# Node updates of a four-layer graph network: transfers in two parts, and a copy and a matmul group moved in the last layer

**Profile.** One profiled execution on the slowest core, in us unless ns is written; L12 is line 12 of the kernel. 1 busy time (PEld: TensorE's weight loads), 2 busy tenths in 40 slices (PEclk: granted clock), 3 DMA queues, 4 the chain that ended last, 5 costly groups with the idle time before them and its releaser, 6 DMA issues. The chain is left out here.

```text
span 2939.7 us, 28245 instructions
## 1 busy us (share of the span) xinstructions
PE 1858.5 (63%) x5728; PEld 924.0 (31%) x5728; DVE 2027.2 (69%) x3762; ACT 848.9 (29%) x1465; POOL 1728.9 (59%) x2163
## 2 busy tenths in 40 slices
PE   2469999995666611165542111777776598898885
PEld 2334444444444400022211110333333233333332
DVE  6857767666888789655557787656555477777763
ACT  0000000001211222245520122333333366655553
POOL 1077777765555472277722221777775777777764
PEclk9889999996777755577765555888989699999997
DMA  2034444442112111111114201121221444444441
GB/s 62 11 95 131 119 120 132 113 115 58 47 46 51 25 46 54 46 25 25 25 34 135 75 20 32 40 62 56 61 57 56 121 123 130 125 131 124 132 127 38
DMA packets 136578, 222.47 MB, mean 76 GB/s; under 512 B 40207, under 2 KB 61590, under 8 KB 135671
## 3 DMA queue, kind: packets, MB, share of 16 engines
q1 hardware_dynamic: 94160, 183.85, 20.5%
q0 software_dynamic: 38400, 37.35, 6.6%
q10 hardware_dynamic: 3958, 0.63, 0.1%
HBM read 176.83 MB, written 66.66 MB: 83 GB/s over the span
## 5 line engine op out<-in xcount | busy, mean ns | idle before, releaser
L1124 POOL DMA_INDIRECT G<-ta,ST x400 | 393.1, 983 | 313.1 <-issue 113.7
L1129 PE MATMUL ps<-ident,H 128*128 128x128 f32 x500 | 115.3, 373 | 490.3 <-DVE H L894 490.3
L1013 PE MATMUL ps<-big,W0S 128*128 128x512 f32 x800 | 353.9, 596 | 7.6 <-DVE big L1053 7.6
L878 ACT ACTIVATE SQ<-XC 128x512 f32<-128x512 f32 x200 | 125.9, 630 | 663.5 <-DVE XC L873 547.5
L2116 POOL DMA_INDIRECT XD<-tb,ST x200 | 243.5, 1218 | 76.9 <-issue 59.4
L2127 POOL DMA_INDIRECT out_dram<-XG,SCT x200 | 227.6, 1138 | 101.5 <-issue 53.3
L951 POOL DMA_INDIRECT G<-in_x_dram,ST x200 | 192.5, 963 | 158.1 <-ACT ST L918 98.1
L1129 PEld LDWEIGHTS ps<-ident,H 128*128 128x128 f32 x500 | 76.8, 187 | 555.5 <-DVE H L894 542.1
L959 POOL DMA_INDIRECT XG<-in_x_dram,ST x200 | 190.4, 952 | 61.0 <-issue 61.0
L1013 PEld LDWEIGHTS ps<-big,W0S 128*128 128x128 f32 x800 | 149.2, 191 | 177.8 <-issue 169.8
L882 DVE TENSOR_REDUCE SM<-SQ 128x8 f32<-128x512 f32 x200 | 136.2, 681 | 68.7 <-ACT SQ L878 66.9
(11 more groups left out here) (435 smaller groups left out, 4581.7 us busy)
## 6 DMA issues: line engine op xcount, KB each, us to landing
ta<-XD SPq DMA_DIRECT2D x50, 256.0 KB
W0S<-ew_d SPq DMA_DIRECT2D x25, 512.0 KB
TY<-rcnt_d SPq DMA_DIRECT2D x25, 512.0 KB
ta<-in_x_dram SPq DMA_DIRECT2D x25, 500.0 KB
tb<-in_x_dram SPq DMA_DIRECT2D x25, 500.0 KB
G<-in_x_dram SPq DMA_DIRECT2D x50, 250.0 KB
out_dram<-XG SPq DMA_DIRECT2D x50, 250.0 KB
FL<-same_prev_d SPq DMA_DIRECT2D x150, 64.0 KB, 2.5
```

Source lines behind the costliest of these rows:

```text
L1013: ins = nc.tensor.matmul(PS[2 + 2 * h + m][:], W0S[:, g, 2 * m:2 * m + 2, :].rearrange("p l o -> p (l o)"), MASKED[h][g], start=(g == 0), ...
L1124: nc.gpsimd.indirect_dma_start(G[k][:, c, :], None, table, bass.IndirectOffsetOnAxis(ap=ST[k][:, 0, c:c + 1], axis=0)).then_inc(sem(f"{nam ...
L1129: ins = nc.tensor.transpose(out[:, j * P:(j + 1) * P], hrow(k, j), ident[:])
```

**Timings so far.**

| | us |
|---|---|
| time, median of 3 runs | 2938.72 (2937.49 to 2941.65) |
| the profiled execution, its own time | 2941.37 |
| span of its trace | 2939.7 |

**Task.**

```python
h = jnp.maximum(_layernorm(x, axis=-1), 0.0)
x = x + _L3_gnn_ref(h, edge_attr_4, ...)

def _L3_gnn_ref(x, edge_attr, ...):        # x is h here
    m = x @ W
    xi, xj, ea = ew * m[dst], ew * m[src], ew * (edge_attr[:, :3] @ We + be)
    h = concatenate([xi, xj, ea]) @ Wpre + bpre            # one row for each edge
    # mean, standard deviation, minimum and maximum of h over the edges of each target
    agg = concatenate([mean, mn, mx, std])
    o2 = agg * (logd / avg_log)
    out = concatenate([m, agg, o2, o2 * (avg_log / logd)]) @ Wpost + bpost
    gi, gh = out @ Wih + bih, x @ Whh + bhh
    r, z = sigmoid(ir + hr), sigmoid(iz + hz)
    n = tanh(i_n + r * h_n)
    return (1.0 - z) * n + z * x
```

**Modification.** In the all-nodes stage each load and each store becomes two DMAs, of 112 and of 13 partitions, and the waits count both. In the last layer the copy of the targets' indices goes from GpSimd to ScalarE, which makes it behind the table load of the same pair, with the wait for the rows written two pairs before. TensorE does the matmuls that finish a pair's totals ahead of the turn back of the pair before, and VectorE does the scaling that they need ahead of the next pair's scan of sums.

```diff
--- before.py
+++ after.py
@@ -1822,6 +1822,7 @@
 
         DP = 125
         DW = 4 * DP
+        PARTS = (slice(0, 112), slice(112, DP))
         CYCLE = 8
         DROUNDS = (UNITS - 10) // CYCLE
         assert UNITS == CYCLE * DROUNDS + 10
@@ -1855,12 +1856,14 @@
             @block.sync
             def _(sp):
                 def load(i, k):
-                    sp.dma_start(G[k][0:DP].rearrange("p c d -> p (c d)"), x_u[:, bass.ds(i, 1), :].rearrange("p a c -> p (a c)")).then_inc(sem(f"d landed {k}"), 16)
+                    for q in PARTS:
+                        sp.dma_start(G[k][q].rearrange("p c d -> p (c d)"), x_u[q, bass.ds(i, 1), :].rearrange("p a c -> p (a c)")).then_inc(sem(f"d landed {k}"), 16)
 
                 def store(i, k):
                     sp.wait_ge(sem("d o"), i + 1)
                     sp.sem_inc(sem("d sp turn"), 1)
-                    sp.dma_start(out_u[:, bass.ds(i, 1), :].rearrange("p a c -> p (a c)"), OD[k].rearrange("p c d -> p (c d)")).then_inc(sem(f"d written {k}"), 16)
+                    for q in PARTS:
+                        sp.dma_start(out_u[q, bass.ds(i, 1), :].rearrange("p a c -> p (a c)"), OD[k][q].rearrange("p c d -> p (c d)")).then_inc(sem(f"d written {k}"), 16)
                 load(0, 0)
                 load(1, 1)
                 for i in range(2, 8):
@@ -1878,12 +1881,12 @@
                 store(UNITS - 2, 0)
                 store(UNITS - 1, 1)
                 for k in range(2):
-                    sp.wait_ge(sem(f"d written {k}"), 16 * (UNITS // 2))
+                    sp.wait_ge(sem(f"d written {k}"), 32 * (UNITS // 2))
 
             @block.gpsimd
             def _(pool):
                 def biased(i, n, j):
-                    pool.wait_ge(sem(f"d landed {j % 2}"), 16 * n + 16)
+                    pool.wait_ge(sem(f"d landed {j % 2}"), 32 * n + 32)
                     if not (isinstance(i, int) and i < 8):
                         pool.wait_ge(sem("d o"), i - 7)
                     pool.sem_inc(sem("d pool turn"), 1)
@@ -2040,7 +2043,7 @@
                 def output(i, n, k, j):
                     dve.wait_ge(sem("d back"), i + 1)
                     if not (isinstance(i, int) and i < 2):
-                        dve.wait_ge(sem(f"d written {k}"), 16 * n)
+                        dve.wait_ge(sem(f"d written {k}"), 32 * n)
                     nc.vector.tensor_tensor(OD[k], rows(PS[0][:])[0:DP], YD[j][0:DP], ALU.add).then_inc(sem("d o"), 1)
                 centre(0, 0, 0)
                 centre(1, 1, 1)
@@ -2115,11 +2118,7 @@
                     for c in range(8):
                         nc.gpsimd.indirect_dma_start(G3[k][:, c, :], None, tb, bass.IndirectOffsetOnAxis(ap=ST[k][:, 0, c:c + 1], axis=0)).then_inc(sem(f"l3 landed {k}"), 16)
 
-                def write_rows(i, n, k):
-                    if not (isinstance(i, int) and i < 2):
-                        pool.wait_ge(sem(f"l3 written {k}"), 128 * n)
-                        pool.sem_inc(sem("l3 out turn"), 1)
-                    nc.gpsimd.tensor_copy(SCT[:, k, :], LI[:, bass.ds(i, 1), 2, :].rearrange("p a c -> p (a c)")).then_inc(sem("l3 dst staged"), 1)
+                def write_rows(i, k):
                     pool.wait_ge(sem("l3 dst staged"), i + 1)
                     pool.wait_ge(sem("l3 rows"), i + 1)
                     pool.sem_inc(sem("l3 out turn"), 1)
@@ -2133,9 +2132,9 @@
                     if exists(i + 5):
                         gather_rows(i + 5, 1 - k)
                     if began(i - 1):
-                        write_rows(i - 1, r - 1 + k, 1 - k)
+                        write_rows(i - 1, 1 - k)
                 rounds(pool, body, first=2, peel=2, tail=4)
-                write_rows(NPAIR - 1, NPAIR // 2, 0)
+                write_rows(NPAIR - 1, 0)
                 for k in range(2):
                     pool.wait_ge(sem(f"l3 written {k}"), 128 * (NPAIR // 2 + 1 - k))
 
@@ -2225,6 +2224,11 @@
                     nc.scalar.activation(VAR, VAR, ACT.Ln).then_inc(sem("l3 var log"), 1)
                     act.wait_ge(sem("l3 var log"), i + 1)
                     nc.scalar.activation(MM[k][D:P, :], VAR, ACT.Exp, scale=0.5).then_inc(sem("l3 std"), 1)
+
+                def targets(i, n, k):
+                    if not (isinstance(i, int) and i < 2):
+                        act.wait_ge(sem(f"l3 written {k}"), 128 * n)
+                    nc.scalar.activation(SCT[:, k, :], LI[:, bass.ds(i, 1), 2, :].rearrange("p a c -> p (a c)"), ACT.Copy).then_inc(sem("l3 dst staged"), 1)
 
                 def normalise(i, k):
                     ln_square(act, k, "l3", i)
@@ -2263,6 +2267,7 @@
                     act.wait_ge(sem("l3 n sum"), i + 1)
                     nc.scalar.activation(NT, RH[:], ACT.Tanh, bias=col(C_IN)).then_inc(sem("l3 n"), 1)
                     load_log_exp(act)
+                    targets(i, r, k)
                     if exists(i + 4):
                         normalise(i + 4, k)
                     if exists(i + 6):
@@ -2320,12 +2325,12 @@
                         nc.tensor.matmul(PS[3][:], bd[("mmA", "mmB")[h]][:], MM[k][:, c], start=False, stop=False)
                         ins = nc.tensor.matmul(PS[3][:], bd[("xxA", "xxB")[h]][:], S2[k][:, c], start=False, stop=False)
                     ins.then_inc(sem("l3 aggregates used"), 1)
-                    if began(i - 1):
-                        back(i - 1)
                     for h, c in enumerate(both):
                         pe.wait_ge(sem("l3 scaled"), 2 * i + h + 1)
                         ins = nc.tensor.matmul(PS[3][:], bd[("sumA", "sumB")[h]][:], ZZ[:, c], start=False, stop=(h == 1))
                     ins.then_inc(sem("l3 total"), 1)
+                    if began(i - 1):
+                        back(i - 1)
                     if began(i - 1):
                         pe.wait_ge(sem("l3 sz"), i)
                     nc.tensor.matmul(PS[5][:], bd["hr"][:], own(i), start=True, stop=False)
@@ -2406,12 +2411,12 @@
                         weighted(1)
 
                 def body(i, r, k):
-                    if exists(i + 1):
-                        sums(i + 1)
                     dve.wait_ge(sem("l3 scalers landed"), 32 * i + 32)
                     for h, c in enumerate(both):
                         dve.wait_ge(sem("l3 q"), 2 * i + h + 1)
                         nc.vector.tensor_tensor(ZZ[:, c], PS[6 + h][:], SC[:, c], ALU.mult).then_inc(sem("l3 scaled"), 1)
+                    if exists(i + 1):
+                        sums(i + 1)
                     if exists(i + 1):
                         maxima(i + 1, 1 - k)
                     if began(i - 1):
```

**Forecast.** The prediction took GpSimd to bound the all-nodes stage once the store wait ends, and GpSimd's copy and its wait to lie on the last layer's path. Terms 15 + 5 + 16 = 36 us gave about 2902 us, range 2872 to 2926 us.

**After the run.** Change in run time: -0.87%.

The kernel after takes 2915.66 us as the median of 4 runs (2909.62 to 2919.83) against 2939.57 us before (median of 4): a ratio of 0.9913 with a 95% interval of 0.9895 to 0.9932. The medians lie 23.9 us apart, and the ratio stands for 25.6 us, so about 25 us less. The profiled execution took 2915.18 us, with a span of 2913.5 us.

The account below looks back on a forecast made before the run.

Parts of the forecast that it names:

- VectorE's wait for the store was to go, and GpSimd to take over as the bound: All-nodes stage: the split ends 130.1 us of VectorE idle in 350 us; GpSimd, rows adding up to 268 us, then bounds.
- The all-nodes term of 15 us: All-nodes stage: some 25 us less for all 50 units, 10 taken back because a denser VectorE disturbs GpSimd more.
- the small steps that I had named: GpSimd in the all-nodes stage: the same small step takes 201 ns in one place and 447 ns in the other.
- The end of the stage, where the last two stores drain: End of all-nodes stage: an estimated 5 us less, as two 250 KB transfers at 59 GB/s take over 8 us.
- I counted 16 us: Last layer: GpSimd's copy (7.7 us) and the wait for it (18.9 us) go; part returns as a wait for rows.
- GpSimd's 19.4 us of waiting for rows: Last layer: a wait that already cost 19.4 us, as which part of the 27 us saved would come back.
- The strongest way to the other side: GpSimd's small steps stretch from 200 to 450 ns, some 40 us; last-layer rows 0.4 us later per pair, 10 us; near 2968.

**Why the prediction was right in direction and too large.**

The forecast was 2902 us, 36 us less, from three terms: 15 us in the all-nodes stage, 5 us at its end, 16 us in the last layer. About 25 us were measured (2939.57 to 2915.66, ratio 0.9913), inside the range of 2872 to 2926 us.

**Main cause.** Two of the change's parts act in the last layer, the copy moved to ScalarE and the new order on TensorE and VectorE, and they bring most of the gain: 17.9 of the 24.9 us that the two traces differ by between the first output add and the last write. (The same last layer took 636.9 us in another trace and not 628.9, so this share is known to some us only.) The layer has two limits close together: GpSimd's queue of gathers, copies and writes, and the loop of a pair through VectorE and ScalarE. With the copy alone on ScalarE the kernel took 0.9968 of the time before; with the new order alone on TensorE and VectorE 0.9969; with the split alone 0.9976. The three savings of 0.32, 0.31 and 0.24% add up to 0.87%, which is what the whole change saves at 0.9913. By the medians they are 9.2, 9.9 and 9.2 us against 23.9. Each interval is 3 to 4 us to either side, so no part is shown to take from another, and a loss of a few us is not excluded.

**In the all-nodes stage VectorE's wait for the store was to go, and GpSimd to take over as the bound: right.** VectorE's wait for stores fell from 130.1 to 27.6 us in 350 us of the stage, and its wait for GpSimd's biased add rose from 1.2 to 59.6 us. That GpSimd then sets the stage is shown by taking work from it: with two Newton steps instead of three, the stage of the kernel after went from 398.5 to 344.5 us.

**The all-nodes term of 15 us: mis-sized, it measured 4.7.** I had taken 25 us of waiting that GpSimd loses, and given 10 back for a denser VectorE. Over the whole stage (403.2 us before, 398.5 after) GpSimd's idle time fell by 17.3 us and its busy time rose by 12.6, from 297.5 to 310.2. The growth was not in the small steps that I had named: some got longer (203 to 344 ns) and others shorter (447 to 257 ns), and together they took 168.3 us before and 162.1 after in the 350 us. It was in GpSimd's two large operations: the biased add went from 1280 to 1576 ns and the combine from 1239 to 1374 ns. Before, 44.5 of the combine's 49.6 us lay in VectorE's pauses, and the biased add ran mostly beside the output add and a reduction. After, 42.6 of the combine's 57.8 us and 15.9 of the biased add's 61.5 overlap with the one VectorE instruction that doubled (782 to 1447 ns); before it was 2.5 and 3.4 us. Put otherwise, the store's wait had held the stage hardly above the pace that GpSimd then sets by itself: with two Newton steps instead of three the stage took 375.3 us with whole transfers and 344.5 with the split, so with a lighter GpSimd the same split is worth 30.8 us.

**The end of the stage, where the last two stores drain: 5 us forecast, 2.3 measured** (8.9 to 6.6 us from the last output add to the first gather, and 6.7 with the split alone). The estimate went by 59 GB/s, which is the mean of the stage with its pauses; in the microseconds shown in which the whole transfers ran they moved 123 to 131 GB/s.

**The last layer: nearly the right sum from a wrong account, by luck.** I counted 16 us, all from the copy, and said that the order hardly brings the rows earlier. The layer got 17.9 us shorter, but the copy alone gave about 9 us and the order alone about 9. This step failed twice. First, I took GpSimd's 19.4 us of waiting for rows as something spread over the pairs. In the trace it is nearly all two waits of 9.23 us behind the last gathers, with a third of 9.03 us just past the stretch that I had read, and there the pairs' own loop sets the pace. With the copy alone on ScalarE GpSimd was through its gathers 25.6 us sooner, and most of that came back there: those waits grew from 27.5 to 48.6 us. Second, I looked at when the rows come in one pair and not at the step from pair to pair: VectorE waited 0.65 us in each for ScalarE before the scan of sums, the two scalings fill that time, and the early step fell from 23.45 to 22.80 us. This shows in the trace with VectorE's half of the order alone, where that wait is gone. VectorE's half reached 0.9953 of the time before, both halves 0.9969. TensorE's half, the totals ahead of the turn back, was not tried alone; no gain of it is shown. A cost that nobody had counted is small: the moved copy holds ScalarE until the rows of two pairs before are written, for 7.5 us in the layer.

**The strongest way to the other side, 2968 us,** needed GpSimd's small steps to stretch by 40 us and the rows to come later. GpSimd's busy time in the stage rose by 12.6 us, none of it in the small steps, and the rows came earlier.

**What to carry to other kernels.**

When one wait is removed, price the gain by the next limit behind it, and count what the pause was good for: here GpSimd's combine ran in VectorE's pauses in 1239 ns, and took 1374 ns when they were gone. Where two loops run at nearly the same pace, read the step from pair to pair early, late and in the tail: each part of a change may move another stretch, and a large wait in a sum of rows may stand only at the end. Before crediting a part, ask for each engine in the loop which idle time it fills; a small gap of every pair (0.65 us here) was worth about as much as a copy that was taken away altogether.

**What the runs showed of the hardware.**

A transfer of 125 partitions kept 5 of the 16 DMA engines busy (share 0.32 to 0.34 at 123 to 131 GB/s), the parts of 112 and 13 partitions about 13 on the mean of a microsecond (0.83 at 231 GB/s) and more than 15 in its better half (0.97 from 2061.5 to 2062.0 us). The Trainium skill, "DMA: Bandwidth & Descriptors", section "Why a DMA increments its semaphore by 16 and not by 1", says that a DMA runs on the largest number of engines up to 16 that divides its outermost size: 5 for 125, 16 for 112, 13 for 13. The trace agrees with the 5, and with a DMA of more than 13 engines among the parts; the 13 of the smaller part cannot be read by itself, since parts of both sizes run at once.

VectorE's L894 and GpSimd's two large operations delay each other whole instructions at a time. The timeline after has both orders, the same three instructions in two units:

```profile
2056.86 1.78 DVE L894 SCALAR_TENSOR_TENSOR H<-XC,SM 128x512 f32<-128x512 f32 x1
...
2065.42 0.69 DVE L894 SCALAR_TENSOR_TENSOR H<-XC,SM 128x512 f32<-128x512 f32 x1
```

```profile
2056.85 1.24 POOL L1924 TENSOR_TENSOR XD<-XD 128x500 f32<-128x500 f32 x1
...
2058.04 1.72 POOL L1893 TENSOR_TENSOR XD<-G,CB 128x512 f32<-128x512 f32 x1
...
2065.52 1.70 POOL L1924 TENSOR_TENSOR XD<-XD 128x500 f32<-128x500 f32 x1
...
2067.18 1.26 POOL L1893 TENSOR_TENSOR XD<-G,CB 128x512 f32<-128x512 f32 x1
```

Where GpSimd's combine starts first (2056.85) it keeps its 1.24 us, and VectorE's instruction ends 0.55 us after it (1.78 us in place of 0.69); GpSimd's next add then takes 1.72 us. Where VectorE starts first (2065.42) it keeps its 0.69 us, and the combine takes 1.70. The Trainium skill, "SBUF — State Buffer", section "SBUF: two separate sides", states that the two engines share a port pair which, when VectorE's operation has two SBUF inputs and GpSimd's reads SBUF, whichever starts first holds for the whole instruction; these lines agree, though no run here took the overlap away to price it by itself.

Not all of the store's wait went, and its rest has another cause than the transfer: after the change SyncE waits 232.6 us in the 350 us stretch for GpSimd's biased add, which releases the next load, and the store stands behind that load in its queue (the load's two parts go out at 2060.00, the store's at 2061.18, with the DMA engines idle before). That store's rows had been ready since 2047.65 us, when their output add ended.
